# Layer 0 of a two-layer transformer kernel: another order of value products, dense pieces and gates within the attention slots

## The edit

The three value units of a group run back to back in one slot (every fourth), after a single wait for all exponentials of the group. A dense piece runs in each of the other three slots instead of in twelve slots in a row. It always stands ahead of the third unit of maximum scores; before, that was so only in the first 12 slots, and later it stood last in the slot. On VectorE the gate (or the addition) of the slot before stands ahead of the first maximum instead of behind it. The buffer for the transposed input gets a fourth place.

```diff
-        NQ, NV, NX = 3, 3, 3
+        NQ, NV, NX = 3, 3, 4
...
             n, c = divmod(s - FFN0, 16)
-            return (n, c) if 0 <= n < 2 * B and c < 12 else (None, None)
+            return (n, c // 4 * 3 + c % 4) if 0 <= n < 2 * B and c % 4 < 3 else (None, None)
...
-                if s < HEADS:
-                    max_unit(s, 0)
                 n, c = ffn_at(s - 1)
                 if n is not None:
                     if c < NI0:
...
                 if s < HEADS:
+                    max_unit(s, 0)
                     max_unit(s, 1)
                     max_unit(s, 2)
...
-            def values(y, u):
+            def values(y):
                 n, G = divmod(y, 2)
                 b = n // REP
-                if u == 0:
-                    if y:
-                        pe.wait_ge(y_copied, y)
-                pe.wait_ge(exp_done, (4 * y + 3) * 3 + u + 1)
-                for a, c in UNITS[u]:
-                    for j in range(4):
...
-                if u == 2:
-                    ins.then_inc(pv_done, 1)
+                if y:
+                    pe.wait_ge(y_copied, y)
+                pe.wait_ge(exp_done, (4 * y + 4) * 3)
+                for u in range(3):
+                    for a, c in UNITS[u]:
+                        for j in range(4):
...
+                ins.then_inc(pv_done, 1)
...
-                for u in range(3):
-                    y = group_at(s, u)
-                    if y is not None:
-                        values(y, u)
+                y = group_at(s, 0)
+                if y is not None:
+                    values(y)
                 y = group_at(s, 3)
                 if y is not None:
                     transpose_y(y)
                 if keys:
                     key_scores(i, 2)
-                if i < 0:
-                    dense(s)
+                dense(s)
                 if maxima:
                     max_scores(s, 2)
...
-                if i >= 0:
-                    dense(s)
                 if s % HKV == 0 and s and s // HKV <= STEPS:
                     transpose_max(s // HKV - 1)
```

More of the change, by code:

```diff
@@ L900, in key_scores @@
                 ins.then_inc(st_ready, 1)
-            def values(y, u):
+            def values(y):
                 n, G = divmod(y, 2)
                 b = n // REP
-                if u == 0:
-                    if y:
-                        pe.wait_ge(y_copied, y)
-                pe.wait_ge(exp_done, (4 * y + 3) * 3 + u + 1)
-                for a, c in UNITS[u]:
-                    for j in range(4):
[L911 to L915, removed]
-                if u == 2:
-                    ins.then_inc(pv_done, 1)
+                if y:
[4 more added lines that the diff above has]
+                        for j in range(4):
+                            ins = nc.tensor.matmul(
+                                ps_y[VW * j:VW * (j + 1), a * P:T],
+                                v_pad[:, b % NV * TPB + a, 4 * G + j, :],
+                                probs[:, 4 * G + j, UCOL[u] + c:UCOL[u] + c + T - a * P],
+                                start=(a == 0), stop=(u == 2), skip_group_check=True)
+                ins.then_inc(pv_done, 1)
             def transpose_y(y):
```

## The computation

```python
x = L0_attn_x                          # 4 x 512 x 256
xn = _layernorm(x, axis=-1)
x = x + attn0(xn) + ffn0(xn)           # the change lies in this line
xn = _layernorm(x, axis=-1)
x = x + attn1(xn) + moe(xn)
...
# attn0: 32 query heads over 8 key heads of size 8, rotary, causal
scores = einsum('bhtd,bhsd->bhts', q, k) / sqrt(8) + causal_mask
y = einsum('bhts,bhsd->bhtd', softmax(scores), v)
# ffn0: 256 -> 1024 -> 256, Hadamard transforms around the weights
x = silu(x_gate) * x_up
x = (fwht(x * SU_dp) / 64) @ W_down.T * (Wscale_dp * 64)
```

## Baseline

| what | value |
|---|---|
| time, median of 3 | 1122.56 us (1120.76 to 1128.84) |
| span of the profiled execution | 1126.1 us |
| TensorE busy | 1073.2 us, 95% of the span |
| VectorE busy | 703.5 us, 62% |
| ScalarE busy | 656.2 us, 58% |
| GpSimd busy | 451.0 us, 40% |
| maxima on VectorE (L710), 512 | 230.3 us, mean 487 ns |
| exponentials on ScalarE (L623), 384 | 187.9 us, mean 526 ns |
| dense gate-up matmuls (L958), 480 | 117.2 us, mean 387 ns |

### One profiled run, no edit

One profiled execution on the slowest core, in us unless ns is written; L12 is line 12 of the kernel. 1 busy time (PEld: TensorE's weight loads), 2 busy tenths in 40 slices (PEclk: granted clock), 3 DMA queues, 4 the chain that ended last, 5 costly groups with the idle time before them and its releaser, 6 DMA issues. The chain is left out here.

```text
span 1126.1 us, 25117 instructions
## 1 busy us (share of the span) xinstructions
PE 1073.2 (95%) x7605; PEld 662.0 (59%) x7606; DVE 703.5 (62%) x2445; ACT 656.2 (58%) x1339; POOL 451.0 (40%) x521
## 2 busy tenths in 40 slices
PE   6889999999999999999889889999999999999998
PEld 3466666666666656564665545555555555555566
DVE  6876666566665666762349846566566656565668
ACT  4325554545555444547444757777877787777741
POOL 4234032223122000000220057777777777777620
PEclk9899999999999999999989979999999999999999
DMA  7501030113111211102111567484657645578387
GB/s 248 113 11 33 12 64 11 33 31 54 33 32 32 44 33 23 23 2 58 38 44 32 148 141 245 149 265 138 191 173 224 206 142 182 179 230 280 105 309 294
DMA packets 81789, 129.66 MB, mean 115 GB/s; under 512 B 32884, under 2 KB 53109, under 8 KB 81142
## 3 DMA queue, kind: packets, MB, share of 16 engines
q1 hardware_dynamic: 61852, 77.13, 24.3%
q0 software_dynamic: 15360, 47.21, 13.2%
q10 hardware_dynamic: 4448, 3.72, 1.1%
HBM read 97.57 MB, written 30.05 MB: 113 GB/s over the span
## 5 line engine op out<-in xcount | busy, mean ns | idle before, releaser
L710 DVE CUSTOM_DVE_ANT_0 a_masked<-a_ps_s,a_mask 128x512 bf16<-128x512 f32 (+3 forms) x512 | 230.3, 487 | 161.5 <-PE a_ps_s L877 159.3
L623 ACT ACTIVATE a_probs<-a_ps_e 128x512 f32<-128x512 f32 (+1 forms) x384 | 187.9, 526 | 119.9 <-PE a_ps_e L898 118.6
L1930 PE MATMUL e_ps_gu<-e_w_gu,e_xT 128*64 x640 | 208.8, 470 | 2.2 <-ACT e_s_gu L1745 1.6
L1930 PE MATMUL e_ps_gu<-e_s_gu,e_xT 128*64 128x352 f32 x640 | 208.8, 470 | 0.0
L188 POOL DMA_INDIRECT yn<-rows,inv x160 | 159.2, 995 | 121.2 <-DVE inv L1456 61.8
L1706 POOL DMA_INDIRECT y<-e_y,dst x160 | 164.5, 1028 | 58.5 <-issue 28.0
L1955 PE MATMUL e_ps_y<-e_w_d,e_hT 88*64 x640 | 151.5, 379 | 0.9 <-DVE e_hT L1822 0.9
L1955 PE MATMUL e_ps_y<-e_s_d,e_hT 88*64 88x256 f32 x640 | 151.5, 379 | 0.0
L895 PE MATMUL a_ps_e<-a_qT,a_kT 75*128 75x512 bf16 (+3 forms) x512 | 140.8, 303 | 2.1 <-ACT a_probs L623 1.6
L877 PE MATMUL a_ps_s<-a_kT,a_qT 72*128 72x512 bf16 (+3 forms) x512 | 132.3, 302 | 4.5 <-DVE a_headmax L710 2.6
L1930 PEld LDWEIGHTS e_ps_gu<-e_w_gu,e_xT 128*64 128x64 f32 x640 | 81.7, 137 | 91.7 <-issue 89.1
(11 more groups left out here) (259 smaller groups left out, 1880.1 us busy)
## 6 DMA issues: line engine op xcount, KB each, us to landing
e_w_gu<-e_gu SPq DMA_DIRECT2D x64, 352.0 KB
e_w_d<-e_down SPq DMA_DIRECT2D x64, 176.0 KB
a_qT<-qk_parts SPq DMA_DIRECT2D x45, 192.0 KB
e_w_gu<-y SPq DMA_DIRECT2D x8, 768.0 KB
qk_parts<-a_stage SPq DMA_DIRECT2D x16, 256.0 KB, 2.6
qkv<-y SPq DMA_DIRECT2D x12, 256.0 KB
e_w_d<-y SPq DMA_DIRECT2D x4, 768.0 KB
yn<-rows,inv POOLq DMA_INDIRECT x160
```

What stands on the lines that cost most here:

```text
L623: nc.scalar.activation(probs[:, i % HKV, UCOL[u]:UCOL[u + 1]], ps_e[:, (i * 3 + u) % 2, 0:w], ACT.Exp, scale=SCALE0).then_inc(exp_done, 1)
L710: ins = V.tensor_tensor_reduce(masked[:, n % 2, c:c + w], ps_s[:, n % 2, c:c + w], mask[:, T - w:T], 1.0, -3e38, ALU.add, ALU.max, headmax ...
L1930: ins = nc.tensor.matmul(ps_gu[r * SEG:(r + 1) * SEG, j % 2, 0:2 * INTER1], xT[:, j // 2 % 2, j % 2, k * P + r * SEG:k * P + (r + 1) * SEG ...
```

## Measured

Change in run time: +1.2%.

The kernel after takes 1138.6 us (median of 4 runs, 1133.35 to 1139.86) against 1123.64 us for the kernel before in the same runs. The ratio is 1.012, 95% interval 1.0093 to 1.0147: slower by 15 us. The profiled execution has a span of 1138.0 us, 11.9 us more than before.

A forecast was written before the change was run, and what follows sets the result against it. The prediction took TensorE, nearly without pause, to set the pace in the attention stage, so only losses between pieces could be gained: 11 + 3 - 6, about 8 to 9 us, giving 1113 us, between 1102 and 1124.

The forecast's parts named there:

- down pieces that leave the first slots: Lead-in: two down pieces of 1.72 us leave it, where TensorE has room; a cost of 3 us.
- ScalarE's idle time in the last ones: Tail without dense work: ScalarE idles during 2.3 us of value products in one slot; a cost of 3 us.
- The fixed cost of each piece of value products: TensorE, 32 groups: about 0.13 us per piece; merging three saves 0.26 us each, 8 us, gaps maybe 3 more.
- The gain at the gate: Gate-up pieces waiting for VectorE's gate, about 9 us in all; gate first on VectorE gains 3 us.
- The rest of the sum: Whole kernel: gains of 11 and 3 us less costs of 6 us, about 8 to 9 us gained.
- The strongest way to the other side: VectorE's gate ahead of maxima holds TensorE 0.4 us in 64 gate slots: about 1139 us; slower by over 1%: 0.08.

## Afterwards

### Why the prediction was wrong

The prediction was 1113 us (1102 to 1124), a gain of 8 to 9 us; measured were 1138.6 us, a loss of 15 us by medians. Slots are numbered s as in the kernel; their times are read from the profiled timelines.

**The step that failed** is the list of what stands against the gain. It held two entries, down pieces that leave the first slots and ScalarE's idle time in the last ones. The move of the dense piece to the place ahead of the third maximum also puts it ahead of the front pieces of the next tiles (transposes of x, transposes of the rotary parts, projection), and that was not priced at all. ScalarE took its work in program order: its copy of the parts (the transposed rotary parts, 1.02 us) is listed ahead of the next slot's tanh, and after the change it waits for transposes that TensorE does only after the dense piece, so that a tanh whose input was there ran 1.5 us late. ScalarE stood idle at that copy for 25.7 us in 11 waits, 4.4 us before. With the front pieces put back ahead of the dense piece, and nothing else changed, the kernel took 1120.36 us against 1125.5 us before (ratio 0.9961, 0.9936 to 0.9987): 17.3 us less by the trace in slots 12 to 92, the ten stretches of eight slots that carry front pieces. **The front pieces behind the dense piece are the main cause of the slowdown.** With TensorE's order left as it was and ScalarE's copy alone moved behind the next slot's tanh and exponentials, 10.5 of these 17.3 us came back in the trace (the whole kernel took 1129.85 us), all in the slot after the transposes of the parts (5.98 us to 4.86 us). The other 7 us lie in the slot of the transposes itself, 4.43 us to 3.71 us when they run ahead of the dense piece; there they fill TensorE's 0.44 us wait for the gate, and the copy of the transposed x no longer stands ahead of the tanh. Which of the two counts for more was not tried.

The Trainium skill says the same of the queue in "TensorE: Matmul & The Clock Gate", section "Architectural detail: the array is 16× 32×32, not 1× 128×128": ScalarE's and VectorE's queues are strictly first in, first out. The trace agrees: of the 2.38 us for which ScalarE stood idle at the copy, the tanh behind it had its input for the last 0.6.

**The fixed cost of each piece of value products** was right. It was forecast as 0.26 us per group and perhaps a little more; the merged piece takes 2.29 us, the three pieces took 2.58. For 32 groups that is 9.3 us, against 8 us and up to 3 more in the forecast. The Trainium skill names a possible reason in "TensorEngine Tiling (Array Packing)", section "Tiling Modes": a change of the tiling mode drains TensorE. The trace has 0.29 us for two pieces fewer, each of which meant one change to tiles of 128x32 and one back; that a drain is the cause was not tried.

**The gain at the gate**, forecast as 3 us, was about right in size where the front pieces were put back: from 75 to 515 us the idle time of the weight loads of gate-up pieces that the gate ended was 3.3 us in 11 waits, against 6.8 us in 18 before. (The forecast had put these waits at 9 us before the change.) In that run the slots 12 to 124, which hold the same number of dense pieces in both kernels, took 408.7 us against 421.0 us before: 12.3 us less, of which 27 groups at 0.29 us are 7.8 us and some 4 us are left for the gate and the other waits, which the runs do not separate.

**The two costs at the ends** came out near their sizes, the second in part by luck. Down pieces leaving the first slots were to cost 3 us: slots 124 to 128 take 3.2 us more and the lead-in 0.7 us less, 2.5 us net. ScalarE's idle time in the last slots was to cost 3 us: slots 128 to 139 take 3.8 us more, but about half of that, 2 us, lies in one slot of 5.19 us in which TensorE's granted clock was down, against 3.18 and 3.29 us in the two like it, and the forecast had no such term. With the last four groups split as before, these slots took 22.3 us again, as before the change, and the whole kernel 1133.02 us.

**The rest of the sum** was too large as well. With the front pieces put back the kernel gained only 4 to 5 us of the 8 to 9 forecast: in that trace the 12.3 us of gain stand against 3.2 us in slots 124 to 128, 2.6 us in slots 128 to 139 and a lead-in that is 2.2 us longer, where the forecast had 14 against 6. With the last groups split too, the lead-in of the trace was only 0.6 us longer, so its share is not settled.

**The strongest way to the other side** was named as VectorE holding TensorE back, with the gate ahead of the maxima, at 1139 us. The time came out there by luck, not for that reason: with the first maximum put ahead of the gate again, the kernel took 1157.46 us. The new order on VectorE is worth 18 to 19 us in this arrangement.

### What to carry to other kernels

When a piece of work is moved on one engine, look at every piece it now passes, and at the instructions on the other engines that wait for those pieces: on an engine that works in program order, as ScalarE did here, they hold up whatever is listed behind them. Undo the place first, not the wait: the largest wait listed for TensorE's matmuls (9.1 us, for ScalarE's copy of the value sums) was taken away by an earlier copy and the time did not fall (1142.96 us), as the tanh and the exponentials came late through the same queue. And a gain on one engine, such as fewer and larger pieces, should be checked where that engine does not set the pace, here the last slots, where ScalarE was busy for 4.62 of 5 us in one stretch and TensorE for 3.96.

### What the runs showed of the hardware

TensorE's granted clock fell in the last slots only where the value products were together there: in all five traces with that order, while in the three with split products, the kernel before among them, it stayed at 1.00 past the start of the last slot with key scores (slot 139). In the kernel after it was 0.65 and 0.67 of full in the ten microseconds from 535 us on, a mean that lies between its levels of 2.4 and 1.2 GHz; in the kernel before it stayed at 1.00 until 540 us, past the start of that slot at 536.5. What TensorE had done before differs little: it was busy for 3.96 of 5 us in one stretch (525 to 530 us) and 4.46 in the next, against 4.38 to 4.73 in the kernel before (515 to 540 us). The slot that met the low clock, with its merged value products, took 5.19 us, the two like it 3.18 and 3.29 us.
